# A graph network with attention: normalization on ScalarE, a smaller fill, and other places for bias, edge products and late masks

### What is the reference?

```python
def weighted(x, src, dst, w, W1, b1, W2, b2):
    nb = segment_sum(w[:, None] * x[src], dst)
    out = x @ W1.T + b1 + (nb + nb * x) @ W2.T + b2
    out = where(out >= 0, out, 0.2 * out)
    return out / maximum(sqrt(sum(out * out, axis=1, keepdims=True)), 1e-12)

def attention(x, src, dst, attr, Wq, bq, Wk, bk, Wv, bv, We, Ws, bs):
    q, k, v, e = x @ Wq + bq, x @ Wk + bk, x @ Wv + bv, attr @ We   # 4 heads of 64
    logits = sum_per_head(q[dst] * (k[src] + e)) / 8
    a = softmax of logits over the edges of one dst
    return segment_sum((v[src] + e) * a, dst) + x @ Ws + bs

x1 = _layernorm(x + weighted(x, ...))
out = _layernorm(x1 + attention(relu(attention(x1, ...)), ...))
```

### What was edited?

In `e0` the edge products are spread over the steps from 12 on, and GpSimd makes the masks of the last 49 steps. In `n0` and `n2` ScalarE normalizes, as scale times row plus shift, VectorE works out the shift, and in `n0` inversion, normalization and the projection's additions come one iteration later. `Project` has two banks for each half. `n2` has no product of ones and bias: GpSimd adds the bias, spread over the partitions, to the rows of `x1` before the product with the identity. In `e1` and `e2` VectorE sets the columns of ones of the values alone, where GpSimd filled all of `kvj`.

```diff
 edge_pass_weighted:
-    BUSY = T - s.blocks - 8
+    BUSY, FIRST, LATE = T - s.blocks - 8, 12, s.tiles
-    edges_due = due(s.trios, BUSY)
+    edges_due = {FIRST + i: c for i, c in due(s.trios, BUSY - FIRST).items()}
 gpsimd:
+            for i in range(LATE, T):
+                e.wait_ge(summed, i - R + 1)
+                e.tensor_scalar(mask[:, i % R, :], k["iota"][:], k["local"][:, i:i + 1], ring.weight[:, i:i + 1],
+                                ALU.is_equal, ALU.mult).then_inc(late_masked, 1)
 tensor:
-                e.wait_ge(masked, i + 1)
+                e.wait_ge(masked, min(i + 1, LATE))
+                if i >= LATE:
+                    e.wait_ge(late_masked, i - LATE + 1)
 vector:
-                if i < T:
+                if i < LATE:
...
 NodeTools:
+    def shift(self, e, b):
+        u = b % self.n
+        e.wait_ge(self.inverted, b + 1)
+        e.scalar_tensor_tensor(self.by[:, u:u + 1], self.mv[:, u, 0:1], -1.0, self.rs[:, u:u + 1],
+                               ALU.mult, ALU.mult).then_inc(self.shifted, 1)
     def normalize(self, e, b, out, x):
-        e.wait_ge(self.inverted, b + 1)
-        e.tensor_scalar(out, x, self.mv[:, u, 0:1], self.rs[:, u:u + 1], ALU.subtract, ALU.mult)...
+        e.wait_ge(self.shifted, b + 1)
+        e.activation(out, x, ACT.Identity, bias=self.by[:, u:u + 1], scale=self.rs[:, u:u + 1])...
...
 Project:
-        self.psum = [[ph.psum("proj0")], [ph.psum("proj1"), ph.psum("proj2")]]
+        self.psum = [[ph.psum(f"proj{half}{n}") for n in range(2)] for half in range(2)]
...
 node_pass_resnorm, vector, one iteration:
         sum_up(b - 1); neighbours(b + 1); leaky(b - 1)
-        project.add_bias(e, b - 3, 0)
-        residual(b - 1)                    # floor, reciprocal, residual, statistics
-        project.add_bias(e, b - 4, 1)
-        normalized(b - 1)                  # invert, normalize
+        tools.invert(e, b - 2)
+        project.add_bias(e, b - 4, 0)
+        floor(b - 1)
+        tools.shift(e, b - 2)
+        flip(b - 1)
+        project.add_bias(e, b - 4, 1)
+        residual(b - 1)                    # residual, statistics
 node_pass_resnorm, scalar, one iteration:
         turn_x.copy(e, b - 3); turn_y.copy(e, b)
+        tools.root(e, b - 2)
         square and root of the norm of b - 1
-        tools.root(e, b - 1)
+        tools.normalize(e, b - 2, ...)
 node_pass_resnorm, sync, one iteration:
-        store_cols(b - 3); project.store(b - 3); store x1 of b - 1; load(b + 3)
+        store_cols(b - 3); project.store(b - 4); load(b + 3); store x1 of b - 2
...
 node_pass_last:
+            @block.gpsimd
+            def _(e):
+                e.wait_ge(w_got, 32)
+                for b in range(B):
+                    u = b % NODE_AHEAD
+                    e.wait_ge(block_got[u], 32 * (b // NODE_AHEAD + 1))
+                    e.tensor_tensor(x1[:, u, :], x1[:, u, :], bias, ALU.add).then_inc(biased, 1)
 tensor:
-                    e.matmul(to, ones[:], bias, start=False, stop=False)
+                    e.wait_ge(biased, b + 1)
                     e.matmul(to, k["ident"][:], x1[:, u, :], start=False, stop=True).then_inc(rest_done, 1)
 vector:
-                    for b in going:
-                        normalize(b)
+                    for b in going:
+                        tools.shift(e, b)
 scalar:
-                for b in range(B):
-                    tools.root(e, b)
+                for i in range(len(pairs) + 1):
+                    for b in pairs[i - 1] if i else []:
+                        ...
+                        tools.normalize(e, b, y[:, b % N, :], rows[:, b % N, :])
+                    for b in pairs[i] if i < len(pairs) else []:
+                        tools.root(e, b)
...
 edge_pass_attention:
 gpsimd:
-                e.memset(kvj[:], 1.0).then_inc(ones_set, 1)
 vector:
-                e.wait_ge(cleared, 6)
-                e.wait_ge(ones_set, 1)
+                e.memset(kvj[:, 2:, :, C:HV], 1.0).then_inc(cleared, 1)
+                e.wait_ge(cleared, 7)
```

More of the change, by code:

```diff
@@ L604, in edge_pass_weighted @@
     edges = EdgeProducts(ph, k, s, t, edge_table)
-    edges_due = due(s.trios, BUSY)
+    edges_due = {FIRST + i: c for i, c in due(s.trios, BUSY - FIRST).items()}
     plain = PlainMasks(ph, k, s, mask_table, k["q"][:, edges.width:])
     sums = [ph.psum(f"sum{u}") for u in range(SUMS)]
-    masked, added = ph.sem("masked"), ph.sem("added")
+    masked, late_masked, added = ph.sem("masked"), ph.sem("late_masked"), ph.sem("added")
     acc, summed = k["acc"], ring.summed
@@ L697, in __init__ @@
         self.rs = ph.sb("rs", [P, n])
+        self.by = ph.sb("by", [P, n])
         self.eps = ph.sb("eps", [P, 1])
-        self.eps_set, self.stats_done, self.spread_done, self.root_done, self.inverted, self.normal = (
-            ph.sem(n) for n in ("eps_set", "stats_done", "spread_done", "root_done", "inverted", "normal"))
+        self.eps_set, self.stats_done, self.spread_done, self.root_done, self.inverted, self.shifted, self.normal = (
+            ph.sem(n) for n in ("eps_set", "stats_done", "spread_done", "root_done", "inverted", "shifted", "normal"))
     def set_eps(self, e):
@@ L724, in invert @@
         e.reciprocal(self.rs[:, u:u + 1], self.rs[:, u:u + 1]).then_inc(self.inverted, 1)
+    def shift(self, e, b):
[3 more added lines that the diff above has]
+                               ALU.mult, ALU.mult).then_inc(self.shifted, 1)
     def normalize(self, e, b, out, x):
         u = b % self.n
-        e.wait_ge(self.inverted, b + 1)
-        e.tensor_scalar(out, x, self.mv[:, u, 0:1], self.rs[:, u:u + 1], ALU.subtract, ALU.mult).then_inc(self.normal, 1)
+        e.wait_ge(self.shifted, b + 1)
+        e.activation(out, x, ACT.Identity, bias=self.by[:, u:u + 1], scale=self.rs[:, u:u + 1]).then_inc(self.normal, 1)
 class Turn:
@@ L792, in multiply @@
         lo, hi = self.PARTS[half]
-        banks = self.psum[half]
-        to = banks[b % len(banks)][:, 0:hi - lo]
+        to = self.psum[half][b % 2][:, 0:hi - lo]
         if b == 0:
@@ L797, in multiply @@
         e.wait_ge(self.turn.copied, b + 1)
-        if b >= len(banks):
-            e.wait_ge(self.added[half], b - len(banks) + 1)
+        if b >= 2:
+            e.wait_ge(self.added[half], b - 1)
         e.matmul(to, self.turn.cols[:, b % 2, 0, :], self.w[:, 0, lo:hi], start=True, stop=False)
@@ L810, in add_bias @@
                 e.wait_ge(self.rows_stored[b % 2], 16 * (b // 2))
-            e.tensor_tensor(self.rows[:, b % 2, :], self.psum[0][0][:], self.bias[:, lo:hi], ALU.add).then_inc(self.added[0], 1)
+            e.tensor_tensor(self.rows[:, b % 2, :], self.psum[0][b % 2][:], self.bias[:, lo:hi], ALU.add).then_inc(self.added[0], 1)
         else:
@@ L826 @@
 class FirstRows:
-    BEGIN, SPARE = 3, 13
+    BEGIN, SPARE = 3, 14
     def __init__(self, ph, t, own_table, ring):
@@ L867, in node_pass_resnorm @@
         y, o, o2, proj_rows, x1 = (first.spare[:, lo * D:hi * D].rearrange("p (u c) -> p u c", u=u) for lo, hi, u in (
-            (0, 2, 2), (2, 4, 2), (4, 6, 2), (6, 10, 2), (10, 13, 3)))
+            (0, 2, 2), (2, 5, 3), (5, 7, 2), (7, 11, 2), (11, 14, 3)))
         ss = ph.sb("ss", [P, 2])
@@ L884, in _ @@
             def _(e):
-                for b in range(B + 3):
-                    if b >= 3:
+                for b in range(B + 4):
+                    if in_range(b - 3):
                         project.store_cols(e, b - 3)
[L888 to L891, removed]
+                    if in_range(b - 4):
+                        project.store(e, b - 4)
                     if b + first.BEGIN < B:
@@ L895, in _ @@
                         first.load(e, b + first.BEGIN)
+                    if in_range(b - 2):
+                        n = b - 2
+                        e.wait_ge(tools.normal, n + 1)
+                        e.dma_start(x1_table[n * P:(n + 1) * P, :], x1[:, n % 3, :]).then_inc(x1_stored[n % 3], 16)
                 project.all_stored(e)
@@ L939, in sum_up, with floor @@
                 def sum_up(b):
-                    u = b % 2
                     e.wait_ge(lin_done, b + 1)
-                    if b >= 2:
-                        e.wait_ge(tools.normal, b - 1)
-                    e.tensor_tensor(o[:, u, :], lin[u][:, 0:D], own[:, b % NODE_AHEAD, :], ALU.add).then_inc(summed, 1)
+                    if b >= 3:
+                        e.wait_ge(tools.normal, b - 2)
+                    e.tensor_tensor(o[:, b % 3, :], lin[b % 2][:, 0:D], own[:, b % NODE_AHEAD, :], ALU.add).then_inc(summed, 1)
                 def leaky(b):
-                    u = b % 2
                     e.wait_ge(summed, b + 1)
-                    e.scalar_tensor_tensor(o2[:, u, :], o[:, u, :], LEAKY, o[:, u, :], ALU.mult, ALU.max).then_inc(leaked, 1)
-                def residual(b):
+                    e.scalar_tensor_tensor(o2[:, b % 2, :], o[:, b % 3, :], LEAKY, o[:, b % 3, :], ALU.mult, ALU.max).then_inc(leaked, 1)
```

(58 more changed lines are left out.)

### What did one profiled run look like?

The page is one execution under the profiler, slowest core; times in us unless marked ns, Lnnn a source line. Parts: engine busy times, 40 slices in busy tenths (PEclk is TensorE's granted clock), DMA queues, the critical chain, the costliest instruction groups (busy, mean ns, idle before and its releaser), DMA issues. The chain is left out here.

```text
span 4571.8 us, 108781 instructions
## 1 busy us (share of the span) xinstructions
PE 4165.2 (91%) x17818; PEld 3191.7 (70%) x17818; DVE 3800.5 (83%) x20658; ACT 2981.0 (65%) x10684; POOL 3159.2 (69%) x2982
## 2 busy tenths in 40 slices
PE   4999999998878999999999998979999999999988
PEld 3887777774546777777777775557777777777755
DVE  5555555557869999999999998879999999999986
ACT  2333333332317889898898896129999999999970
POOL 7677777760058778788787882188888888888840
PEclk9999999999989999999999999989999999999999
DMA  5887887774568888888888884578888888888844
GB/s 163 248 254 240 242 239 240 239 217 137 163 186 262 256 250 262 253 258 257 253 262 257 260 260 126 182 224 258 258 253 259 258 259 258 259 254 258 254 143 153
DMA packets 770799, 1064.69 MB, mean 233 GB/s; under 512 B 111308, under 2 KB 588586, under 8 KB 770135
## 3 DMA queue, kind: packets, MB, share of 16 engines
q0 software_dynamic: 171184, 540.40, 39.6%
q1 hardware_dynamic: 598952, 517.34, 37.4%
HBM read 906.14 MB, written 151.16 MB: 231 GB/s over the span
## 5 line engine op out<-in xcount | busy, mean ns | idle before, releaser
L1446 POOL DMA_INDIRECT e_kv<-kv,src x1664 | 1661.7, 999 | 503.9 <-issue 295.9
L1680 ACT ACTIVATE e_vals<-e_kvj,e_ex 128x65 f32<-128x65 f32 x6572 | 1687.0, 334 | 0.2
L1468 PE MATMUL e_q<-q,e_pick 128*128 x3328 | 1058.8, 400 | 152.3 <-DVE e_logit L1575 103.1
L1575 DVE CUSTOM_DVE_ANT_0 e_kvj<-e_kvj,e_q 128x64 f32<-128x64 f32 x6656 | 1063.5, 215 | 6.6 <-PE e_q L1468 3.1
L153 POOL DMA_INDIRECT rows_x<-x_rows,rows_src x783 | 745.3, 952 | 252.6 <-issue 171.0
L1468 PEld LDWEIGHTS e_q<-q,e_pick 128*128 128x128 f32 x3328 | 580.4, 191 | 441.9 <-issue 377.3
L1563 DVE TENSOR_TENSOR e_kvj<-e_kv,e_e 128x512 f32<-128x512 f32 x1110 | 753.4, 679 | 67.6 <-DMA e_kv<-kv,src 52.0
L1510 PE MATMUL e_sum<-e_vals,e_mask 128*128 128x260 f32 x2536 | 785.2, 391 | 21.2 <-ACT e_vals L1680 10.8
L1458 PE MATMUL e_e<-e_we,e_ea 112*128 112x256 f32 x2220 | 672.3, 384 | 38.5 <-DMA e_ea<-attr_tiles 38.4
L1437 POOL TENSOR_SCALAR e_pick<-e_spots,own 128x512 f32<-128x512 bf16 x416 | 692.4, 1664 | 15.5 <-DMA e_spots<-locals 1.9
L1636 DVE TENSOR_TENSOR acc<-acc,e_sum 128x260 f32 x1602 | 669.1, 418 | 36.7 <-PE e_sum L1510 26.5
(11 more groups left out here) (226 smaller groups left out, 4883.2 us busy)
## 6 DMA issues: line engine op xcount, KB each, us to landing
e_ea<-attr_tiles SPq DMA_DIRECT2D x1110, 112.0 KB
edges<-q SPq DMA_DIRECT2D x277, 256.0 KB
e_made<-edges SPq DMA_DIRECT2D x554, 128.0 KB
e_spots<-locals SPq DMA_DIRECT2D x416, 128.0 KB
q<-attr_tiles SPq DMA_DIRECT2D x277, 112.0 KB
e_kv<-kv,src POOLq DMA_INDIRECT x1664
e_plain<-masks SPq DMA_DIRECT2D x396, 64.0 KB
masks<-q SPq DMA_DIRECT2D x208, 64.0 KB
```

Source lines behind the costliest of these rows:

```text
L1446: e.indirect_dma_start(out=kv[:, u, :], out_offset=None, **rows_of(kv_rows, k["src"][:, i:i + 1])).then_inc(kv_got[u], 16)
L1468: e.matmul(pe_q[i % 2][:, 0:D], pick[:, c, at:at + P], rows, start=True, stop=True).then_inc(q_done, 1)
L1575: dot = e.tensor_tensor_reduce(kvj[:, i % 2, h, 0:C], kvj[:, i % 2, h, 0:C], pe_q[i % 2][:, hs], 1.0, 0.0, ALU.mult, ALU.add, logit[:, j % ...
L1680: by_weight = e.activation(vals[:, n % R, h * HV:(h + 1) * HV], kvj[:, 2 + n % NV, h, :], ACT.Copy, scale=ex[:, b % 2, h, r:r + 1])
```

### How long did it take before?

| what | value |
| --- | --- |
| time, median of 3 (lowest, highest) | 4563.72 us (4563.23, 4576.3) |
| the profiled execution: its own time, and its span | 4573.59 us, 4571.8 us |
| busy: TensorE, VectorE, ScalarE, GpSimd | 4165.2, 3800.5, 2981.0, 3159.2 us |
| mean granted clock of TensorE | 0.985 |
| `e0`, with the setup's last gathers | about 60 to 1054 us |
| `n0` | about 1054 to 1301 us |
| `e1` | 1304.4 to about 2818 us |
| `n1` | about 2818 to 2970 us |
| `e2` | about 2970 to 4440 us |
| `n2` | about 4442 to 4572 us |

### What happened to the run time?

Run time went down by 1.6%.

The changed kernel takes 4498.66 us (median of 4 runs, 4490.59 to 4502.46); the kernel before took 4567.95 us over 4 runs beside it (4563.23 to 4576.3). The ratio is 0.984, 95% interval 0.9823 to 0.9856: 69 us faster.

A forecast was written before the change was run, and what follows sets the result against it. Five stages, each with its own limit and divided by barriers, so savings add: 8 (first edge pass) + 5 (masks) + 29 (first node pass) + 18 (attention) + 14 (last node pass) = 74 us, giving 4490 us, range 4460 to 4530.

The forecast's parts named there:

- That TensorE would set the pace: First node pass: with the root one iteration later and a second projection bank, TensorE then bounds; 29 us saved.
- ScalarE's turned copies queue behind the root: First node pass: the root waits for this block's statistics, so TensorE waits 0.67 us; over 49 blocks 33 us.
- The longer fill: First node pass: one longer fill costs 4 us, taken off 33 us to leave 29 us.
- Late masks on GpSimd: Tail of first edge pass: GpSimd takes the mask of 49 steps, saving 0.1 us a step, 5 us.
- The 0.5 us a mask: Tail of first edge pass: GpSimd's time per mask, estimated from its 128x512 pick of 1.6 us.
- Edge products from step 12: First edge pass: with these products later, about 8 us of GpSimd's stall from 120 to 132 us goes.
- The reason given: First edge pass: GpSimd, at most 26 steps ahead, stalls because TensorE began late behind the edge products' weights.
- Attention passes: Start of both attention passes: 8 us taken back in the first, 10 in the second, 18 us together.
- The removal of the fill: Attention passes: VectorE idles 12.81 us at the start behind GpSimd's 10.06 us fill, before which no gather is issued.
- the remaining loads: Start of attention passes: loads of weights still take some microseconds, so 8 and 10 us are taken back.
- Last node pass: Last node pass: dropping the bias product and VectorE's normalization saves 17 us, of which 14 are counted.
- the step forecast: Last node pass: without the 36.6 us bias product, VectorE, relieved of normalization, sets about 1.75 us a block, not 2.11.

### Why the prediction came out right, and where its steps were wrong

The time was forecast as 4490 us, from 74 us of savings; the median fell by 69 us to 4498.66, and the two spans differ by 74.9. The sum held by luck: two misses cancel, 16 us more in the first node pass and 15 us less from the late masks. The hidden node pass, for which the sum had no term, gave 3.4 us; in the kernel before with the projection's second bank it took 152.7 us, against 154.5 before and 151.0 to 152.4 in the changed kernels.

**The main cause: the order of the first node pass, 44.9 of the 74.9 us.** Its block took 4.82 us before and takes 3.88 now, TensorE's own pace: TensorE is busy 12.00 of 12 us in the middle of the pass. That TensorE would set the pace was forecast, and held. Both halves of the new order are needed. The projection's first half is now added one iteration after its product, from a second bank. Putting the addition back alone made the pass 253.4 us, and one bank alone 254.7, against 205.1 changed and 250.1 before; that addition and bank alone in the kernel before gave 232.0, 4.44 us a block. The other 27 us (232.0 to 205.1) come with the rest of the new order: the inversion and the normalization stand one iteration after the statistics, between steps that do not need each other. That ScalarE normalizes is not the cause: with the normalization back on VectorE, in the new order, the pass took 205.7 us and the kernel 4499.66. How the 27 us divide between the inversion, the normalization, the split of the norm's small steps and the third buffer of rows that goes with them was not tried.

**The step that failed there: "ScalarE's turned copies queue behind the root", so moving the root gives back 0.67 us a block.** What ended TensorE's wait was read as its cause. With the root alone put back behind this block's statistics the pass took 205.3 us, 0.2 more than changed. The copies did end TensorE's wait, but copy and root were links of a loop, and the link that counted was the addition that VectorE made in the iteration of its product: with the addition back alone the pass took 253.4 us, with both back 261.3. The size was short too, 29 for 44.9 us: 4.82 less 0.67 leaves 4.15 us, and TensorE needs 3.88. The missing 0.27 us stood in the rows of the kernel before as work. Two products of 256 columns are counted for 0.59 us there, though the next two start 0.43 us after them when nothing is waited for, which hides 0.16 us of the wait. The first two products of 512 columns after the wait read 1.12 us, the next two 1.02, which hides 0.10. The Trainium skill, page "Perfetto Trace Analysis", section "Per-engine timelines", says that the profiler estimates a matmul's end. These rows fit that. The longer fill, put at 4 us, was small: 49 blocks at 0.94 us less are 46 us, and 44.9 came.

**Late masks on GpSimd: 5 us of saving forecast, 10 us lost.** With these masks alone back on VectorE the kernel took 4487.7 us. The 0.5 us a mask, scaled from a pick of 128x512 in 1.6 us, was too low: it took 0.79 us, against 0.34 on VectorE. That was 3.7 us. The Trainium skill, page "GPSIMD Engine Reference", section "Key points", calls the Vector engine about twice as fast for elementwise work. This trace agrees, with 2.3 times. The rest, 6.4 us, no term held: GpSimd's last work now ends with the stage, and its closing drain, which ends 7.84 us after that work, stands in the open; before, VectorE's additions hid it.

**Edge products from step 12: 8 us forecast, 9.6 measured.** With the masks on VectorE in both, the next stage began at 1044.83 us instead of 1054.46; in another kernel with the old order of products it began at 1052.22, so the size is sure to some 2 us. The reason given held: TensorE had begun late, behind the products' loads (7.22 us of waiting with 29 tiles already gathered), and GpSimd, which may gather only so many steps ahead of the sums, stood nearly still from 120 to 132 us; with the products later it is busy 8.95 of these 12 us.

**Attention passes: 18 us forecast; the first sum of edge rows came 4.5 us sooner in the first and 5.7 in the second.** Counted from the start of the stage it was 14.05 and is 9.54 us, and 13.62 and 7.95 us. The removal of the fill is right, the remaining loads were put too low: by the rows the bias load in one pass and the first edge product in the other now end the wait. The stages are 6.6 and 9.9 us shorter in the two profiled executions. Seven profiled kernels have the changed passes and two the old ones: the second pass takes 1455.8 to 1464.1 us in the seven and 1468.6 and 1472.2 in the two, the first 1497.3 to 1508.1 and 1514.7 and 1505.7. So the second is shorter in every one of the seven, while the first overlaps and is not told from chance; where the second gains more than its start was not tried.

**Last node pass: 14 us forecast, 10.4 measured, and not by the step forecast.** The bias product is gone and TensorE's busy time in the pass fell from 116.7 to 79.8 us, but VectorE does not go at 1.75 us a block: four blocks take mostly 8.3 to 9.7 us, 2.1 to 2.4 a block, where at full clock they took 8.7 to 9.5 before. The groups show the new wait, loads of rows: GpSimd stands 72.3 us and TensorE 20.0 us for them. In the program each load of a ring of five blocks is issued behind the store of normalized rows. That this queue sets the pace was read, not tried. Some 7 of the 10.4 us are, by an estimate from the rows, one stretch of the kernel before (4514 to 4532 us): the granted clock was 0.77, 0.50 and 0.59 there, where 0.50 is the lower of its two levels (1.2 GHz). TensorE had been busy 6.00 of the 6 us before, and four blocks took 15.6 us instead of 8.7. The pass took 129.5 and 131.9 us in the two kernels with the bias product and 116.3 to 125.2 in the seven without, so a gain is clear, its size and cause less so.

### What carries over to other kernels?

Where each engine shows a short wait for the next one, add up the steps from one iteration's instruction to the same instruction of the next; if they make the period, it is a loop, and the edge to move is the one with a consumer in the same iteration that could wait for the next. The late consumer needs its second buffer: either without the other gave nothing here.

Before an engine that stood idle is given the last work of a stage, look at what it does between its last instruction and the barrier: that time was hidden and becomes part of the stage.

### What did the runs show of the hardware?

GpSimd's closing drain ended 7.8 us after its last instruction in the first edge pass, whether that was a gather (1022.12 after 1014.30) or a mask that came 40 us after the gathers (1053.65 after 1045.81). In the last node pass, which has no gathers, it ended 0.07 us after the last addition (4486.62 after 4486.55). In the kernel before, the drain that closes the attention passes, whose last work is a gather, ended 6.7 and 6.4 us after it, and that of the setup 3.3 us after its last gather. That gathers in the same block make the difference fits these rows; it was not tried.

GpSimd's time is not in proportion to the columns: 0.79 us for 128x128 float32 with two operations, 1.6 us for 128x512 from bfloat16 with one.
